# Attention stage of a fused layer: new loop orders on four engines, and 24 weight pieces kept on chip between their mean and their rounding

**Trace summary.** One profiled execution on the slowest core, in us unless ns is written; L12 is line 12 of the kernel. 1 busy time (PEld: TensorE's weight loads), 2 busy tenths in 40 slices (PEclk: granted clock), 3 DMA queues, 4 the chain that ended last, 5 costly groups with the idle time before them and its releaser, 6 DMA issues.

```text
span 953.7 us, 16690 instructions; the slowest of 8 cores (935.7 to 953.7 us)
## 1 busy us (share of the span) xinstructions
PE 826.5 (87%) x4692; PEld 393.6 (41%) x4692; DVE 691.6 (73%) x1319; ACT 506.0 (53%) x854; POOL 182.1 (19%) x228
## 2 busy tenths in 40 slices
PE   2999888878887777435799999999999999999995
PEld 1444444444444443212344444444444444444442
DVE  0025778778786787614889888888889888988882
ACT  1335888879887888412354343535353435444351
POOL 3000454343443443301000000000000000000000
PEclk9999999999998999767989999999999999999999
DMA  9996898897987876771334242334334342333132
GB/s 136 168 233 192 251 244 255 237 228 228 248 224 213 217 243 211 125 218 45 70 64 89 68 110 59 97 78 100 76 80 92 85 101 55 78 67 78 29 80 81
DMA packets 147625, 132.35 MB, mean 139 GB/s; under 512 B 121680, under 2 KB 121808, under 8 KB 146640
## 3 DMA queue, kind: packets, MB, share of 16 engines
q1 hardware_dynamic: 142032, 116.09, 46.4%
q0 software_dynamic: 5504, 15.21, 10.6%
HBM read 108.72 MB, written 12.58 MB: 127 GB/s over the span
## 4 chain that ended last, share of the span: by engine, by line
PE 63%; DMA 11%; DVE 10%; issue 9%; ACT 6%; DVEq 1%; POOL 0%; SPq 0%; ACTq 0%; POOLq 0%
PE ps L628 22%; PE pt L637 22%; DMA stg<-w1t 7%; PE ps L618 6%; PE ps L471 3%; PE pt L471 3%; DMA xT<-od 2%; PE ps L493 2%; DVE work L939 2%; PE ps L483 2%; PE ps L504 2%; DMA tern<-wv 2%; DVE tern L974 1%; DVE wmp L955 1%; ACT work L733 1%
## 5 line engine op out<-in xcount | busy, mean ns | idle before, releaser
L628 PE MATMUL ps<-tern,xT 128*128 128x512 fp8e4 x1024 | 231.4, 385 | 18.3 <-DMA xT<-xT 12.7
L628 PEld LDWEIGHTS ps<-tern,xT 128*128 128x128 bf16 x1024 | 101.3, 99 | 144.1 <-issue 27.4
L457 POOL TENSOR_TENSOR work<-work,stg 128x1024 f32<-128x1024 f32 x16 | 38.0, 2376 | 452.4 <-DVE work L1065 452.4
L637 PE MATMUL pt<-tern,vt 128*128 128x512 fp8e4 x512 | 111.8, 379 | 0.0
L1083 DVE SCALAR_TENSOR_TENSOR vt<-ps,scp,stg 128x512 f32<-128x512 f32 x128 | 89.7, 741 | 18.5 <-PE ps L628 17.9
L809 ACT ACTIVATE vt<-vt 128x1024 f32<-128x1024 f32 x64 | 66.0, 1053 | 32.5 <-DVE vt L1083 32.3
L887 DVE TENSOR_TENSOR_SCAN work<-below,work 128x520 f32<-128x520 f32 (+1 forms) x40 | 45.3, 1133 | 49.1 <-ACT work L691 42.5
L756 ACT ACTIVATE stg<-stg,scp 128x1024 int32<-128x1024 f32 x64 | 72.0, 1142 | 13.6 <-DMA stg<-w1t 13.0
L1089 DVE TENSOR_REDUCE sct<-vt 128x1 f32<-128x1024 f32 x64 | 77.4, 1212 | 1.2 <-ACT vt L809 1.2
L618 PE MATMUL ps<-xT 128*128 128x512 bf16 x256 | 59.5, 387 | 21.0 <-DMA xT<-od 19.4
L795 ACT ACTIVATE wts<-work 128x1024 f32<-128x1024 f32 x16 | 16.9, 1057 | 114.2 <-DVE work L1030 114.2
(11 more groups left out here) (127 smaller groups left out, 1306.1 us busy)
## 6 DMA issues: line engine op xcount, KB each, us to landing
stg<-w1t SPq DMA_DIRECT2D x64, 512.0 KB, 7.6
stg<-w2t SPq DMA_DIRECT2D x64, 512.0 KB, 5.5
wts<-xtm SPq DMA_DIRECT2D x16, 512.0 KB, 4.2
xT<-xdm POOLq DMA_DIRECT2D x4, 1024.0 KB, 34.4
od<-work SPq DMA_DIRECT2D x32, 128.0 KB, 5.3
out<-work SPq DMA_DIRECT2D x8, 512.0 KB, 2.9
out<-stg SPq DMA_DIRECT2D x8, 512.0 KB, 3.0
tern<-wv POOLq DMA_DIRECT2D x2, 1024.0 KB, 20.1
```

The lines of the kernel that those rows point to most:

```text
L628: mm = pe.matmul(ps[s % 4][:, 0:512], N1T[t % 2][:, c * 128:(c + 1) * 128], tern[:, c * 4096 + s * 512:c * 4096 + (s + 1) * 512], start=(c ...
L637: mm = pe.matmul(ps_z[half], N2F[t % 2][bb][:, c2 % 8 * 128:(c2 % 8 + 1) * 128], tern[:, 32768 + c2 * 1024 + half * 512:32768 + c2 * 1024 ...
```

**Timings so far.**

| | before |
|---|---|
| time, median of 3 runs (lowest to highest) | 952.7 us (950.92 to 953.53) |
| the profiled execution: its own time, its span | 955.26 us, 953.7 us |
| TensorE matmul busy | 826.5 us (87%) |
| VectorE busy | 691.6 us (73%) |
| ScalarE busy | 506.0 us (53%) |
| GpSimd busy | 182.1 us (19%) |
| DMA moved, HBM read | 132.35 MB, 108.72 MB |
| spans of the eight cores | 935.7 to 953.7 us |

**Computes.**

```python
# x: (4, 4096, 1024); H=8 heads, DK=DV=128; w1: (4096, 1024); w2: (1024, 4096)
q = l2norm(x @ Wq); k = l2norm(x @ Wk); v = x @ Wv; alpha = sigmoid(x @ Wg)   # per head
def step(S, qkva):
    q_t, k_t, v_t, a_t = qkva
    S = a_t[..., None] * S + k_t[..., None] * v_t[:, :, None, :]
    return S, einsum('bhkv,bhk->bhv', S, q_t)
x = layernorm(x + scan(step, 0, (q, k, v, alpha)) @ Wo)

def weight_quant(w):
    scale = 1.0 / clip(mean(abs(w)), 1e-5)          # one mean over the whole matrix
    return clip(round(w * scale), -1.0, 1.0) / scale
def act_quant(x):
    scale = 127.0 / clip(max(abs(x), axis=-1), 1e-5)
    return clip(round(x * scale), -128.0, 127.0) / scale
def bitlinear(x, w, b):
    return einsum('bsd,fd->bsf', act_quant(rmsnorm(x)), weight_quant(w)) + b
x = layernorm(x + bitlinear(gelu(bitlinear(x, w1, b1)), w2, b2))
```

**Change tried.**

1. TensorE: in each unit the scores and the turning of the keys are issued ahead of the outputs of the unit before. ScalarE: the copy of the turned keys is issued ahead of the gate's exponential and logarithm. VectorE: in units with queries the four state additions come between the clips, and the next unit's key decay stands ahead of the fourth addition.
2. Sums of absolute values: VectorE takes 50 of the 64 pieces (29 before), ScalarE 14 (35 before). In the first nine units VectorE has 22 of the 27 pieces (9 before).
3. 24 pieces (16 of the first matrix, 8 of the second) are read into the part of `tern` that isn't written yet, stay there after their sum, and are scaled from there into a staging buffer; their second read is dropped. The first 12 of them are the ones summed before unit 0; 12 to 15 are read when the values are done; 32 to 39 once 16 pieces have been scaled.

```diff
@@ -75,6 +75,7 @@
         ld_st = [sem(f"ld_st{i}") for i in range(6)]
+        ld_hold = [sem(f"ld_hold{i}") for i in range(16)]
         ld_wo, ld_b1, ld_b2 = sem("ld_wo"), sem("ld_b1"), sem("ld_b2")
@@ -174,26 +175,44 @@
+        ORDER_M = list(range(12)) + list(range(16, 32)) + list(range(12, 16)) + list(range(40, 64)) + list(range(32, 40))
+        HELD = {**{i: (i, 16) for i in range(16)}, **{32 + i: (8 + i, 32) for i in range(8)}}
+
         def mean_pieces(u):
-            return [i for i in range(MEANS[u], MEANS[u] + mean_count(u)) if i < 64]
+            return ORDER_M[MEANS[u]:MEANS[u] + mean_count(u)]
-        MEAN_V = list(range(MV)) + [mean_pieces(u)[-1] for u in range(-2, NU) if len(mean_pieces(u)) > 1]
+        def mean_on_v(u):
+
+            p = mean_pieces(u)
+            if any(i in HELD for i in p):
+                return [i for i in p if i in HELD or i == p[-1]]
+            return p[3 - 2 - u % 2:] if len(p) == 3 else p[1:] if len(p) == 2 else p if u % 4 == 1 else []
+
+        MEAN_V = list(range(MV)) + [i for u in range(NU) for i in mean_on_v(u)]
         MEAN_A = [i for i in range(64) if i not in MEAN_V]
-        ORDER_L = [("mean", i) for i in range(MV)]
-        for u in range(-2, NU):
-            ORDER_L += [("mean", i) for i in mean_pieces(u)] + [("tern", i) for i in tern_pieces(u)]
+        ORDER_L = []
+        for u in range(NU):
+            ORDER_L += [("mean", i) for i in mean_pieces(u) if i not in HELD] + [("tern", i) for i in tern_pieces(u)]
         SLOT = {w: k for k, w in enumerate(ORDER_L)}
+        def loads(w):
+            return w[0] == "mean" or w[1] not in HELD
+
         def staged(kind, i):
             k = SLOT[kind, i]
-            return ST[k % 6], ld_st[k % 6], 16 * (k // 6 + 1)
+            n = sum(loads(ORDER_L[j]) for j in range(k % 6, k + 1, 6))
+            return ST[k % 6], ld_st[k % 6], 16 * n
+
+        def block(i):
+            b = HELD[i][0]
+            return tern[:, b * 4096:(b + 1) * 4096].bitcast(F32), ld_hold[b], HELD[i][1]
@@ -261,6 +280,8 @@
                 kind, i = ORDER_L[k]
+                if not loads(ORDER_L[k]):
+                    return
                 buf, done, _ = staged(kind, i)
@@ -275,6 +296,13 @@
+            def load_hold(i):
+                buf, done, _ = block(i)
+                if i < 32:
+                    sp.dma_start(out=buf, in_=w1c[:, i // 4, (i % 4) * 1024:(i % 4 + 1) * 1024]).then_inc(done, 16)
+                else:
+                    sp.dma_start(out=buf, in_=w2c[:, i - 32, :]).then_inc(done, 16)
+
             def load_o(t):
@@ -309,13 +337,22 @@
             sp.wait_ge(ld_x[UH - 1], 16)
-            for k in range(MV + 6):
+            for i in range(12):
+                load_hold(i)
+            for k in range(6):
                 load_piece(k)
-            k = MV + 6
+            k = 6
+            sp.wait_ge(v_mm, 2 * NTA)
+            for i in range(12, 16):
+                load_hold(i)
             for u in range(NU):
                     store_o(u - 1)
-                for _ in range(len(mean_pieces(u)) + len(tern_pieces(u))):
+                if u and TERNS[u - 1] < 16 <= TERNS[u]:
+                    sp.wait_ge(t_rd, 16)
+                    for i in range(32, 40):
+                        load_hold(i)
+                for _ in range(sum(i not in HELD for i in mean_pieces(u)) + len(tern_pieces(u))):
                     if k < len(ORDER_L):
@@ -587,12 +624,11 @@
                     gate(u + 2)
+                if has_q(u):
+                    scores(u)
+                turn_keys(u)
                 if u and has_q(u - 1):
                     outs(u - 1)
-                if u >= 0 and has_q(u):
-                    scores(u)
-                if u >= 0:
-                    turn_keys(u)
                 if 0 <= u + 1 < NU:
@@ -750,10 +786,23 @@
                 buf, done, n = staged("tern", i)
-                act.wait_ge(done, n)
+                src = buf
+                if i in HELD:
+                    k = SLOT["tern", i]
+                    src = block(i)[0]
+                    if k >= 6:
+                        before, b = ORDER_L[k - 6]
+                        if before == "tern":
+                            act.wait_ge(t_ok, b + 1)
+                        elif b in MEAN_V:
+                            act.wait_ge(m_pv, MEAN_V.index(b) + 1)
+                        else:
+                            act.wait_ge(m_pa, MEAN_A.index(b) + 1)
+                else:
+                    act.wait_ge(done, n)
                 if i % 32 == 0:
                     act.wait_ge(m_sc, 2 * wi + 2)
-                act.activation(buf.bitcast(I32), buf, AF.Copy, bias=0.0, scale=scp[:, 20 + wi:21 + wi]).then_inc(t_rd)
+                act.activation(buf.bitcast(I32), src, AF.Copy, bias=0.0, scale=scp[:, 20 + wi:21 + wi]).then_inc(t_rd)
@@ -772,10 +821,9 @@
                     pair_decay(u + 1)
+                key_turned(u)
                 if u + 2 < NU:
                     gate_log(u + 2)
-                if u >= 0:
-                    key_turned(u)
                 if jobs:
@@ -950,7 +998,7 @@
             def mean_v(i):
-                buf, done, n = staged("mean", i)
+                buf, done, n = block(i) if i in HELD else staged("mean", i)
                 v.wait_ge(done, n)
@@ -997,11 +1045,22 @@
                     scan(u + 2)
-                for i in jobs:
-                    clip(i)
-                for p in range(unit(u)[3] // 128):
-                    add_state(u, p)
-                if u + 1 < NU:
+                if has_q(u):
+                    for p in range(2):
+                        add_state(u, p)
+                        for i in jobs[p:p + 1]:
+                            clip(i)
+                    add_state(u, 2)
+                    if u + 1 < NU:
+                        key_decay(u + 1)
+                    add_state(u, 3)
+                else:
+                    for i in jobs[0:1]:
+                        clip(i)
+                    add_state(u, 0)
+                    for i in jobs[1:2]:
+                        clip(i)
+                    add_state(u, 1)
                     key_decay(u + 1)
```

More of the change, by code:

```diff
@@ L248, in runs @@
             return ap.rearrange("q (p b r) -> q p b r", b=2, r=65)
-        block = e(nc.Block())
-        @block.sync
+        blk = e(nc.Block())
+        @blk.sync
         def _(sp):
@@ L359, in _ @@
             sp.wait_ge(st_out[1], 8 * PT)
-        @block.gpsimd
+        @blk.gpsimd
         def _(pool):
@@ L457, in _ @@
                 pool.tensor_tensor(YT[t % 4], YT[t % 4], B2, ALU.add).then_inc(a_yb)
-        @block.tensor
+        @blk.tensor
         def _(pe):
@@ L672, in _ @@
                         ffn2(t, bb)
-        @block.scalar
+        @blk.scalar
         def _(act):
@@ L864, in _ @@
             out_sqrt(PT - 1)
-        @block.vector
+        @blk.vector
         def _(v):
```

**Effect.** New time over old: 1.0141, so slower.

The changed kernel takes 966.2 us (965.26 to 967.08, four runs) against 952.7 us on the same chip; the ratio is 1.0141, 95% interval 1.0118 to 1.0164. It is slower by some 13.5 us.

A forecast was written before the change was run, and what follows sets the result against it. No engine was taken as full in the attention stage; a chain across engines, with ScalarE's and VectorE's work, sets the pace. Gains of 0 + 15 + 2 = 17 us off 952.7 gave 936 us, 8 times in 10 between 918 and 948.

The forecast's parts named there:

- The key copy: Attention stage, units 9 to 25: copy of turned keys freed 1.13 us earlier, some 0.4 us a unit won.
- The rival of the forecast: Attention stage: VectorE full in nine early units, later logarithm costing 0.3 us in 40 units; about 960 us; chance slower 0.09.
- VectorE in the first nine units: About 95 to 166 us: 16 us more work against 14 us idle; nothing expected, between 4 us lost and 4 won.
- No second reads for 16 pieces: Units 9 to 25: most of ScalarE's 13.0 us wait for first-matrix pieces goes, 8 us counted.
- Units 9 to 25: About 134 us of the attention stage: VectorE has room for eight more sums; DMA and copy waits together give 15 us.
- Units 26 to 39: End of the attention stage: ScalarE busy 41.94 of 48 us, so the earlier copy brings little, 2 us.
- The feed-forward part: Outside the attention stage: not touched by the change, no gain or loss counted.

**Why the prediction was wrong.**

The kernel got 13.5 us slower where 17 us faster was forecast. The measured kernels give a ladder from 952.4 to 966.2 us, each step one part of the change on top of those before it. The loop orders alone bring 952.4 to 958.9 us (+6.5). Keeping 16 pieces of the first matrix, with 37 instead of 29 sums on VectorE, brings that to 954.5 us (-4.4). Keeping the eight of the second as well brings it to 958.7 us (+4.3). Putting 13 more sums on VectorE brings it to 966.2 us (+7.5). So the main cause is that three of these four parts cost 18.3 us in all, against 4.4 us won by the dropped reads, and that the costs come from the fixed order in which VectorE works: the sums, the late load of a sum, and the later outputs each hold up what the next unit needs from it (of the orders' 6.5 us this is seen for the 4.6 us of TensorE's order; the rest is open, below). The 13 sums are the largest single part, 7.5 us, shown by taking them back.

- *The key copy, issued 1.13 us earlier on ScalarE, was to free about 0.4 us a unit of TensorE's 38.0 us of waiting.* The wait did go, to 1.3 us, and bought nothing. This is the first step that failed: a wait was priced by its length, though the engine that waited didn't set the pace. With the new orders of ScalarE and VectorE alone TensorE's wait fell from 33.9 to 5.0 us on one core, VectorE's wait for the gate's logarithm rose from 34.7 to 55.0 us, and the kernel took 954.3 us instead of 951.5. Gate exponential and logarithm lie on a ring: VectorE clamps the norms, ScalarE takes their inverse root, squares the query, forms the decays and the gate's logarithm, and VectorE scans that ahead of its state additions. By program order the copy was moved from behind this ring into it; that this is why nothing was won is argued, not shown.
- *The rival of the forecast was a kernel of about 960 us: VectorE too full in the first nine units, and the scan held up by the later logarithm, 0.3 us in each of 40 units.* Its first half is what the 13 sums did. Its second isn't seen in the changed kernel, where VectorE's wait for the logarithm is 25.2 us against 35.1 before. That the measured 966.2 us lies on its side is so partly luck. And 0.3 us in 40 units are 12 us, which would have made 965 us and not 960.
- *TensorE's new order had no price in the sum.* It costs 4.6 us in the kernel before (958.9 against 954.3 us) and 3.4 us in the changed one, where the runs alone don't settle it. The outputs now stand behind the scores, and the scores wait for VectorE's query decay. So VectorE, whose next item is the scaling of those outputs, waits for them: 22.2 us on one core with the order, 1.6 us without it.
- *VectorE in the first nine units: nothing, give or take 4 us.* Mis-sized, and with it went the sum. Thirteen sums fewer, ten of them in those units, give 7.5 us back. The forecast set 16 us of new work against 14 us of idle time, as though idle time could be filled anywhere. But VectorE idles at fixed places, and its sums stand at the end of a unit, ahead of whatever comes next. At unit 7 three sums in a row held up the mean of the first matrix, and TensorE with it, for 2.96 us; with one sum there it was 0.48 us. The nine units were also placed too late and too long, at 95 to 166 us: the first key copy is at 88 us and that of unit 9 at 155.7 us.
- *No second reads for 16 pieces: 8 us of DMA waits off.* ScalarE's waits for pieces of the first matrix went from 13.0 us to none, and keeping the 16 pieces is worth 4.4 us, half of what was counted. The 13.0 us were those of the slowest core, while another core waited only 0.7 us. The gain is the slowest core's as well: the mean of the eight cores is 949.4 us with these pieces kept and without. So the wait that was to go was the right one for this metric, and too large. With 16 pieces kept and the 13 sums back on ScalarE, the waits that are left (3.1 to 6.7 us on each core) stand where the remaining pieces of this matrix are read again.
- *The eight kept pieces of the second matrix weren't priced at all.* Their room in `tern` comes free only when 16 pieces have been scaled, in the very unit whose VectorE list has the first of their sums. That sum waited 8.98 us for its load on one core, and ScalarE and TensorE stood 8.62 and 8.28 us with it. Without these eight the kernel is 7.0 us ahead two units later; second reads give some of it back, and 2.8 to 4.3 us remain, of which the 4.3 us (with 13 sums fewer) are clear of the noise. The diff showed both the wait on 16 scaled pieces and the place of the first sum, so this could have been read there.
- *Units 9 to 25: 15 us won.* This is the sum of the copy's and the reads' shares above. By the mean of the eight cores the changed kernel lost 7.7 us from the key copy of unit 9 to that of unit 27, and 7.9 us of loss stand in units 22 and 23 alone, where the eight pieces are loaded.
- *Units 26 to 39: 2 us won.* Nothing was won. Between the key copies of units 27 and 37 the kernel before takes 80.5 us and the one with the orders alone 80.4. In the last two units that one then loses another 2.6 us, of which 1.1 us is only the place of the copy, so some 1.5 us are lost: the last unit takes 8.1 us with the three orders, 7.6 us with those of ScalarE and VectorE alone, and 6.6 us before.
- *The feed-forward part isn't touched.* Right: 558.1 us before and 557.1 us after, from the last outputs to the end on each slowest core.

What stays open: why the orders of ScalarE and VectorE cost the remaining 2 to 3 us; neither was run by itself. Most of it, 2.6 us by the mean of the cores, is lost between the key copies of units 16 and 17, where ScalarE waits for a piece that is read a second time, and not evenly in every unit. The kernels that keep the 16 pieces take 8.2 to 8.5 us there, against 11.6 us with the orders alone and 9.5 before, so part of what those pieces win is what the orders had lost there, and the steps of the ladder would be other ones in another sequence.

**What to carry to other kernels.**

A wait is worth its length only on the engine that sets the pace. Before pricing the removal of one, follow the ring that closes over a whole loop turn, and check that the moved instruction doesn't land on it. Idle time is not room: ask where in the engine's program order it lies, and what stands behind the work that is to fill it. When a buffer is kept to save a read, find the first instruction that needs the new load and the event that frees the room for it; if both fall in the same turn, nearly the whole time of the load is paid by an engine with everything else queued behind it. And when the metric is the slowest core, ask whether a wait read on it is a wait of all cores.

**What the runs showed of the hardware.**

The longer of the two stalls also lowered TensorE's clock for a while. Windows on core 0 (length, busy PE, PEld, DVE, ACT, POOL; granted clock, DMA share, GB/s), first of the changed kernel, then of the one that keeps only the 16 pieces of the first matrix and has no such stall:

```profile
258.00:264.00 6.00, 0.07 (x2) 0.11 (x4) 5.79 (x11) 0.69 (x3) 1.04 (x1) 0.50 1.01 324
264.00:270.00 6.00, 6.00 (x38) 3.44 (x39) 4.68 (x7) 4.80 (x9) 2.44 (x4) 0.66 0.99 322
```

```profile
258.00:264.00 6.00, 3.85 (x43) 2.37 (x42) 5.09 (x11) 3.27 (x7) 1.50 (x2) 1.00 0.69 233
264.00:270.00 6.00, 6.00 (x51) 3.20 (x48) 5.79 (x12) 4.79 (x9) 2.79 (x5) 1.00 0.70 200
```

TensorE was busy 0.07 of 6 us at a granted clock of 0.50, and in the next 6 us, all of them busy, it was granted only 0.66. Six microseconds at 0.66 are 4.0 us of full-speed work, so by this estimate up to 2.0 us more went there. From 264 to 270 us the eight cores are granted 0.59 to 0.79 with the stall and 0.72 or 1.00 without it. The first stall doesn't show it as clearly: the 8 us behind it are granted 0.78, but the kernel with the orders alone, which has no such stall, is granted 0.72 from 144 to 150 us, with TensorE busy for 5.86 of the 6 us. The mean clock of each of the eight cores is 0.949 to 0.955 after and 0.964 to 0.975 before. The Trainium skill, "TensorE: Matmul & The Clock Gate", section "What's actually happening", says that the clock has two levels, 1.2 GHz for an idle array and 2.4 GHz for a busy one. These windows agree: 0.50 where TensorE did almost nothing, 1.00 where core 0 had no stall, and between the two where it picked up work again.
